# Dense projections for most keys and queries of a two-layer attention and expert kernel, with reordered loads

### Which function is being tuned?

```python
x = x + cross_attention_0(layernorm(x), ctx)      # 8 x 128 tokens of 128; ctx 8 x 128 of 96; 16 heads of 8
x = x + experts_top1(layernorm(x))                # router 128 -> 8, each expert 128 -> 512, relu^2, 512 -> 128
x = x + cross_attention_1(layernorm(x), ctx)
x = x + experts_top2_dense(layernorm(x))          # all 8 experts 128 -> 256 -> 128, two gates a token

# one attention
q = x @ Wq + bq;  k = ctx @ Wk + bk;  v = ctx @ Wv + bv         # split in 16 heads of 8
out = softmax(q k^T / sqrt(8)) v @ Wo + bo
```

### What does the change do?

Only half A's keys and queries of layer 0, and half B's queries of layer 1, are still projected in the spaced form. The other keys and queries come from one dense 128 x 512 product each with one evacuation into `dense`, a view of `work`; four DMAs then spread each to its spaced place. Because those DMAs write only 8 of every 32 partitions, the rest of `k4` and `q4` is filled beforehand: half B of `k4` with the negated shift rows on VectorE, half B of `q4` with zeros on GpSimd, and the shift rows of half A of `q4` are zeroed by a DMA ahead of layer 1. TensorE also multiplies constants: twelve products of `ones` before the first data, six fillers in steps 0 to 3, 5 and 6 of layer 0, and two products before the last transposes ahead of the experts. The context and x are loaded in halves, the query weights by ScalarE's queue; `fc` is loaded in eight slices and `xs` zeroed into the slots in four parts between the row shifts of layer 0; b2 is loaded earlier; in layer 1 the gather of the second half is issued behind the first row shift. The clearing of `vaug` moves behind the first statistics, and ScalarE runs one activation on a constant before its first data.

```diff
@@ -46,8 +46,8 @@
 LN_EPS = 1e-5
 
 
-A_COLS = dict(wk=512, wv=128, bk=4, bv=1, bq=4, wq=512)
-R_COLS = dict(wo0=128, bo0=128, rw=8, wk=512, wv=128, wq=512, bq=4, bk=4, bv=1, wo1=128, bo1=128,
+A_COLS = dict(wk=512, wv=128, bk=4, bv=1, bq=4, wq=512, wkd=128, bkd=1, wqd=128, bqd=1)
+R_COLS = dict(wo0=128, bo0=128, rw=8, wk=128, wv=128, wq=128, bq=1, wq4=512, bq4=4, bk=1, bv=1, wo1=128, bo1=128,
...
@@ -216,12 +226,10 @@
         O_T.update({17: 5, 19: 6, 21: 7})
         A_T = {10: 0, 12: 1, 14: 2, 15: 3, 17: 4, 18: 5, 20: 6, 22: 7}
         grouped = lambda n: n % 2 == 0 and n <= 2 * B
-        Q_STEP = {4: (4,), 5: (5,), 6: (6, 7)}
-        QS = lambda layer, i: 4 * layer + i
         FLIP = 2 * (1 - LAG % 2)
-        K_BANK = [[0, 1, 2, 3, 4, 5, 6, 3], [0, 2, 1, 2, 3, 4, 5, 0]]
+        K_BANK = [[0, 1, 2, 3, 4], [0, 1]]
         S_BANK = lambda layer, j: j if layer == 1 and j < 6 else j % 3
-        Q_BANK = [[5, 6, 7, 3], [2, 6, 7, 0]]
+        Q_BANK = [[5, 6, 7, 3], [2]]
         V_BANK = [[5, 6], [7, 6]]
         LN_BANK = [[4, 4], [1, 2], [0, None], [0, 6]]
         LG_BANK = (1, 7)
...
+        FILL = {0: 256, 1: 512, 2: 256, 3: 512, 5: 512, 6: 512}
...
@@ -259,32 +267,68 @@
 
         @block.sync
         def _(sp):
-            sp.dma_start(ctxT[:], ctx_in).then_inc(s_ctx, 16)
+            sp.dma_start(ctxT[:, 0:512], ctx_in[:, 0:512]).then_inc(s_ctx[0], 16)
             sp.dma_start(wa[:, 0:A_FIRST], wa_in[:, 0:A_FIRST]).then_inc(s_wa, 16)
-            sp.dma_start(wa[:, A_FIRST:A_N], wa_in[:, A_FIRST:A_N]).then_inc(s_wq, 16)
+            sp.dma_start(xr[:, HB:B, :], x_in.rearrange("(b t) d -> t b d", t=L)[:, HB:B, :]).then_inc(s_x[1], 16)
+            sp.dma_start(ctxT[:, 512:1024], ctx_in[:, 512:1024]).then_inc(s_ctx[1], 16)
             sp.dma_start(wr[:], wr_in).then_inc(s_wr, 16)
             sp.dma_start(proj[:], proj_in).then_inc(s_fc, 16)
 
-            sp.wait_ge(pool_const, CONSTS)
-            sp.wait_ge(tok_base, 1)
-            for h in range(2):
-                sp.dma_start(slots_x[h].rearrange("(t p) d -> p t d", p=P),
-                             xs[:, HT * h:HT * h + HT, :]).then_inc(s_zero, 16)
-
-            sp.dma_start(fc[:], fc_in).then_inc(s_fc, 16)
+            def zero_slots(h, lo, hi):
+                sp.dma_start(slots_x[h].rearrange("(p t) d -> p t d", p=P)[:, lo:hi, :],
+                             xs[:, HT * h + lo:HT * h + hi, :]).then_inc(s_zero, 16)
 
             def shift_rows(layer):
                 for b in range(B):
                     sp.wait_ge(m_sb, BB(layer, b))
                     sp.dma_start(q4[DH:P:32, :, L * b:L * b + L], mT[:, b % TRR, :]).then_inc(t_row[b % TRR], 16)
+                    if layer == 1 and b == 0:
+                        outputs_in(1)
+                        sp.wait_ge(fc_rdy, TILES)
+                        sp.wait_ge(yt_ps, TILES)
                     if layer == 1 and b >= 1:
                         expert_weights(b - 1)
+                    if layer == 0 and b == 1:
+                        sp.wait_ge(q_fill, 1)
+                        sp.wait_ge(b_done, ring_no(0, "q"))
+                        spread(q4, 3, 1, qb_in)
+                    if layer == 0:
+                        sp.dma_start(fc[:, b, :], fc_in[:, b, :]).then_inc(s_fc, 16)
+                    if layer == 0 and 2 <= b < 6:
+                        if b == 2:
+                            sp.wait_ge(pool_const, CONSTS)
+                            sp.wait_ge(tok_base, 1)
+                        zero_slots(b // 4, *((0, 6) if b % 2 == 0 else (6, HT)))
 
             def expert_weights(e):
                 sp.dma_start(w1[:, e, :], w1_in[:, e, :]).then_inc(s_w12[e], 16)
                 sp.dma_start(w2[:, e], w2_in[:, e]).then_inc(s_w12[e], 16)
 
+            def keys_in(h):
+                sp.wait_ge(k_sb, 5 + h + 1)
+                if h == 1:
+                    sp.wait_ge(st_ps, 4 * B)
+                spread(k4, h, h, k_in[h])
+
+            def queries_in():
+                sp.wait_ge(q_sb, 5)
+                spread(q4, 2, 0, q_in)
+
+            def spread(dst, i, h, landed):
+                for g in range(4):
+                    sp.dma_start(dst[32 * g:32 * g + DH, :, 512 * h:512 * h + 512],
+                                 dense[32 * g:32 * g + 32, i, :]).then_inc(landed, 16)
+
+            sp.wait_ge(k_fill, 1)
+            sp.wait_ge(k_sb, 5)
+            spread(k4, 1, 1, kb_in)
             shift_rows(0)
+            sp.dma_start(b2[:], b2_in).then_inc(s_b2, 16)
+            keys_in(0)
+            keys_in(1)
+            sp.wait_ge(zero_rdy, 1)
+            sp.dma_start(q4[DH:P:32, :, 0:N // 2], zero_rows[:]).then_inc(q_zeroed, 16)
+
             def slots_in(h):
                 sp.wait_ge(scattered[h], 16 * HB)
                 for i, (lo, hi) in enumerate(XS_PARTS):
...
@@ -300,10 +344,7 @@
             slots_in(0)
             slots_in(1)
             outputs_in(0)
-            outputs_in(1)
-            sp.dma_start(b2[:], b2_in).then_inc(s_b2, 16)
-            sp.wait_ge(fc_rdy, TILES)
-            sp.wait_ge(yt_ps, TILES)
+            queries_in()
             shift_rows(1)
             expert_weights(E - 1)
             for half in range(2):
...
@@ -358,8 +393,17 @@
                                         wcol(layer, "bo").unsqueeze(1).to_broadcast([P, 4, D]),
                                         ALU.add).then_inc(bo_added, 1)
 
+            pool.wait_ge(pool_const, 2)
             rsqrt(0, 0)
+            link(nc.gpsimd.memset(earlier[:], float(P)))
+            nc.gpsimd.affine_select(out=earlier[:], in_=earlier[:], pattern=[[1, E], [-1, E], [0, HB]],
+                                    compare_op=ALU.is_gt, fill=0.0, base=0, channel_multiplier=0).then_inc(pool_const, 1)
+            link(nc.gpsimd.memset(ones_bf[:], 1.0))
+            link(nc.gpsimd.affine_select(out=before[:], in_=ones_bf[:], pattern=[[1, P]], compare_op=ALU.is_gt,
+                                         fill=0.0, base=0, channel_multiplier=-1))
             rsqrt(0, 1)
+            nc.gpsimd.memset(q4[:, :, 512:1024], 0.0).then_inc(q_fill, 1)
+            nc.gpsimd.memset(zero_rows[:], 0.0).then_inc(zero_rdy, 1)
             add_bo(0, 0)
             add_bo(0, 1)
...
@@ -407,7 +451,10 @@
 
         @block.scalar
         def _(act):
-            act.dma_start(xr[:], x_in.rearrange("(b t) d -> t b d", t=L)).then_inc(s_x, 16)
+            act.dma_start(xr[:, 0:HB, :], x_in.rearrange("(b t) d -> t b d", t=L)[:, 0:HB, :]).then_inc(s_x[0], 16)
+            act.dma_start(wa[:, A_FIRST:A_N], wa_in[:, A_FIRST:A_N]).then_inc(s_wq, 16)
+            act.wait_ge(ones_rdy, 1)
...
@@ -431,12 +478,25 @@
                 act.wait_ge(lg_ps, 2)
                 nc.scalar.activation(xT[:, 512:1024], ps[:, ring_at(1, "ln"), :], ACT.Copy).then_inc(b_done, 1)
 
-            def keys_evac(layer, i):
-                act.wait_ge(k_ps, 8 * layer + i + 1)
-                half, k = divmod(i, 4)
-                nc.scalar.activation(k4[:, k, 512 * half:512 * half + 512], ps[:, K_BANK[layer][i], :], ACT.Identity,
-                                     bias=bk4[:, layer, k:k + 1],
-                                     accum_out=qk_sums[:, i:i + 1] if layer else None).then_inc(k_sb, 1)
+            def keys_evac(i):
+                act.wait_ge(k_ps, i + 1)
+                nc.scalar.activation(k4[:, i, 0:512], ps[:, K_BANK[0][i], :], ACT.Identity,
+                                     bias=bk4[:, i:i + 1]).then_inc(k_sb, 1)
+
+            def second_keys_evac():
+                act.wait_ge(k_ps, 5)
+                nc.scalar.activation(dense[:, 1, :], ps[:, K_BANK[0][4], :], ACT.Identity,
+                                     bias=wcol(0, "bkd")).then_inc(k_sb, 1)
+
+            def second_queries_evac():
+                act.wait_ge(q_ps, 5)
+                nc.scalar.activation(dense[:, 3, :], ps[:, ring_at(0, "q"), :], ACT.Identity,
+                                     bias=wcol(0, "bqd")).then_inc(b_done, 1)
+
+            def dense_keys_evac(half):
+                act.wait_ge(k_ps, 5 + half + 1)
+                nc.scalar.activation(dense[:, half, :], ps[:, K_BANK[1][half], :], ACT.Identity, bias=wcol(1, "bk"),
+                                     accum_out=qk_sums[:, half:half + 1]).then_inc(k_sb, 1)
 
             def values_evac(half):
                 act.wait_ge(v_ps, 2 + half + 1)
...
@@ -529,11 +588,12 @@
 
             act.wait_ge(s_wa, 16)
             act.wait_ge(dve_const, 1)
+            for i in range(3):
+                keys_evac(i)
+            ln_evac(0, 0)
+            keys_evac(3)
             for i in range(4):
-                keys_evac(0, i)
-            ln_evac(0, 0)
-            for i in range(4):
-                queries_evac(0, i)
+                queries_evac(i)
             attention(0)
 
             def fc_copy(t):
...
@@ -812,26 +870,28 @@
                 place_slots(h)
 
 
-            link(nc.vector.memset(vaug[:], 0.0))
```

(170 more changed lines are left out.)

84 lines of the change are left out of this document (44 added, 40 removed).

### What did one profiled run look like?

How to read it: one execution, slowest core, us unless ns; L and a number is a source line. 1 busy time by engine, 2 the same in 40 slices (tenths; PEclk the granted TensorE clock), 3 DMA queues, 4 the chain that set the end, 5 groups by cost and what they waited for, 6 DMA issues and landing times.

```text
span 263.8 us, 6659 instructions
## 1 busy us (share of the span) xinstructions
PE 231.2 (88%) x2506; PEld 178.0 (67%) x2506; DVE 164.8 (62%) x521; ACT 125.1 (47%) x239; POOL 67.3 (25%) x91
## 2 busy tenths in 40 slices
PE   0979989999996993999999657999988999999993
PEld 0335757776755982999887545677865877777773
DVE  5823746776544572345853676297754896679994
ACT  0464276565574352356575014765546436544440
POOL 8510000001061065245534134275551010000000
PEclk9999999999999599599999856999999999999998
DMA  7999300000014003302110121113120000000101
GB/s 215 437 196 236 138 2 7 5 5 4 2 40 110 2 31 94 90 30 67 37 32 21 49 94 46 40 49 82 47 80 1 0 2 0 0 2 2 40 0 42
DMA packets 13503, 15.69 MB, mean 59 GB/s; under 512 B 1120, under 2 KB 12128, under 8 KB 13216
## 3 DMA queue, kind: packets, MB, share of 16 engines
q1 hardware_dynamic: 11472, 12.77, 17.2%
q0 software_dynamic: 960, 1.97, 2.3%
q10 hardware_dynamic: 1040, 0.52, 0.8%
HBM read 11.18 MB, written 3.95 MB: 57 GB/s over the span
## 4 chain that ended last, share of the span: by engine, by line
PE 74%; DVE 12%; issue 5%; DMA 4%; ACT 2%; another core or an unknown queue 1%; POOL 1%; DVEq 0%; SPq 0%; ACTq 0%
PE ps L1014 12%; PE ps L1187 11%; PE ps L1175 10%; PE ps L1259 7%; PE ps L1249 7%; PE ps L924 6%; PE ps L1054 6%; DVE mx L631 5%; PE ps L1022 4%; PE ps L944 3%; DMA wa<-in_wa 2%; PE ps L978 2%; DMA q<-mT 1%; PE ps L1068 1%; PE ps L937 1%
## 5 line engine op out<-in xcount | busy, mean ns | idle before, releaser
L631 DVE TENSOR_REDUCE mx<-ps 128x4 f32<-128x512 f32 x64 | 41.1, 685 | 31.4 <-PE ps L1014 31.4
L472 ACT ACTIVATE PT<-ps 128x512 f32<-128x512 f32 x64 | 35.9, 590 | 35.6 <-PE ps L1022 35.6
L1014 PE MATMUL ps<-k,q 32*128 32x128 f32 x512 | 39.6, 301 | 8.4 <-DVE mx L631 6.1
L1014 PEld LDWEIGHTS ps<-k,q 32*128 32x128 f32 x512 | 34.0, 203 | 18.9 <-DVE mx L631 15.0
L1022 PE MATMUL ps<-q,k 32*128 32x128 f32 x512 | 39.9, 297 | 0.0
L1022 PEld LDWEIGHTS ps<-q,k 32*128 32x128 f32 x512 | 33.5, 199 | 1.9 <-issue 1.7
L1187 PEld LDWEIGHTS ps<-proj,work 128*128 128x128 f32 x256 | 30.7, 192 | 5.7 <-issue 5.7
L578 ACT ACTIVATE work<-ps,fc 128x512 f32<-128x512 f32 x32 | 21.5, 687 | 24.0 <-PE ps L1175 22.5
L1259 PE MATMUL ps<-proj,work 128*128 x176 | 26.8, 301 | 5.3 <-DVE ys L850 5.2
L1187 PE MATMUL ps<-proj,work 128*128 128x128 f32 x256 | 31.1, 275 | 0.0
L376 POOL DMA_INDIRECT moe_y<-ys,tok_i x22 | 21.6, 981 | 37.2 <-DVE ys L850 23.3
(11 more groups left out here) (144 smaller groups left out, 302.6 us busy)
## 6 DMA issues: line engine op xcount, KB each, us to landing
proj<-in_proj SPq DMA_DIRECT2D x1, 2048.0 KB, 11.9
fc<-in_fc SPq DMA_DIRECT2D x1, 2048.0 KB, 19.5
slots_x<-xs SPq DMA_DIRECT2D x2, 709.5 KB, 17.5
fc<-in_w SPq DMA_DIRECT2D x8, 129.0 KB, 2.3
proj<-in_w SPq DMA_DIRECT2D x8, 128.0 KB, 2.5
wr<-in_wr SPq DMA_DIRECT2D x1, 848.5 KB, 7.6
xs<-slots_x SPq DMA_DIRECT2D x2, 322.5 KB, 3.5
xs<-slots_x SPq DMA_DIRECT2D x2, 258.0 KB, 2.9
```

Of the source, the lines that this page charges most:

```text
L472: nc.scalar.activation(PT[:, j % PTR, :], ps[:, ring_at(layer, ("st", j)), :], ACT.Exp, scale=SCALE).then_inc(b_done, 1)
L631: nc.vector.tensor_reduce(mx[:, b, 4 * g:4 * g + 4], ps[:, S_BANK(layer, j), :].rearrange("p (k m) -> p k m", m=M), axis=AX, op=ALU.max).t ...
L1014: ins = mm(ps[:, S_BANK(layer, 2 * n + i), P * k:P * k + P], q4[r:r + 32, k, L * b:L * b + L], k4[r:r + 32, k, M * b:M * b + M], start=Tru ...
```

### What were the times without the change?

| | us |
|---|---|
| median of 3 runs | 263.82 (262.57 to 269.75) |
| the profiled execution's own time | 265.66 |
| its span | 263.8 |
| PE (TensorE matmul) busy | 231.2 (88%) |
| DVE (VectorE) busy | 164.8 (62%) |
| ACT (ScalarE) busy | 125.1 (47%) |
| POOL (GpSimd) busy | 67.3 (25%) |

### Did it help?

The kernel now needs 1.6% less time.

| | before | after |
|---|---|---|
| median, us | 265.54 (10 runs) | 261.79 (10 runs) |
| lowest to highest, us | 262.57 to 269.75 | 258.86 to 267.58 |
| the profiled execution's own time, us | 265.66 | 260.71 |
| its span, us | 263.8 | 258.9 |
| its mean granted clock | 0.945 | 0.934 |

The ratio of the times is 0.9843, with a 95% interval of 0.9791 to 0.9894: the kernel is 1.6% faster, which is about 4.1 us of the 263.8 from which the forecast started. The medians of the table differ by 3.8 us, the two profiled executions by 4.9. The forecast was 252.6. Executions that ran over 1.5% longer than the shortest of their kernel are left out of every ratio.

A forecast was written before the change was run, and what follows sets the result against it. The prediction took TensorE to bound the stages the change touches, except where a latency hides its work. Its terms, 3.5 + 1.7 + 1.8 + 1.5 + 2.1 + 0.6 = 11.2 us, led from 263.8 to 252.6 us, range 248.5 to 257.5.

The forecast's parts named there:

- The start: Start of the kernel: most key projection passes at the later price, about 2.5 us; halved loads and weight queue, perhaps 1; together 3.5.
- Steps 0 to 7 of layer 0: Layer 0, given as steps 0 to 6: key and query projections shrink, fillers take most of it back; 1.7 us kept.
- The fillers were read as pure cost: Layer 0, steps 0 to 6: fillers of 256 and 512 columns, at 0.4 and 0.9 us, take most of the saving back.
- the row's transfer has the queue to itself: Layer 0, steps 0 to 6: the row's transfer of 3.51 us gets the queue to itself; no separate gain given.
- a wait put at nothing: Layer 0, steps 0 to 6: the fillers fill the wait for the row's transfer of 3.51 us.
- late spreads as the way to the other side: Layer 0 step 8 and layer 1's start: spreading transfers land some 3 us late each, clock falls, 3 us; about 261; within 2%, 0.08.
- The end of layer 0: End of layer 0: eight key projections of layer 1 become two; only those before step 20 count; 1.8 us.
- two of the key projections taken out lie on the chain of waits: End of layer 0: two of about 0.9 to 1.06 us lie on the chain; later ones hide behind other latencies.
- The experts, forecast 1.5: Experts, 84.4 to 98.0 at granted clock 0.75: two extra products may hold it at full; 1.5 us, half the possible gain.
- Dense queries, forecast 2.1: Near 137: four query products of 0.86 us become one, and a tile falls back on about 2.0 us; 2.1 us.
- The start of layer 1: Layer 1's first row is no longer issued behind the second gather and b2; 0.6 us.

### Why was the prediction wrong?

The kernel became 4.1 us faster, not 11.2. The direction held; the range, 248.5 to 257.5, did not. The main cause of the shortfall is that three terms failed: in the profiled executions 10.4 us were gained, close to the 11.2 forecast, and 5.6 us were lost again, 3.0 at step 8 of layer 0, for which the sum had no term, 1.1 at the end of layer 0, where it had a gain of 1.8, and 1.5 at the start of layer 1, where it had a gain of 0.6.

The gain that is left hangs on two parts of the change that save no work. One is the loads issued late and in slices, so that the first row shift (the 8 KB transfer of a batch's row maxima) lands early: with fc and the zeroing of the slots issued whole and early again, that row took 10.73 us and the kernel was at 1.0075 of the kernel before instead of 0.9843. The other is the products of constants: without the eight later ones the kernel was at 1.0001, and TensorE's mean granted clock was 0.900 and 0.919 in the two executions behind that ratio, instead of 0.931 to 0.947. Term by term, in the profiled executions:

- The start, forecast at 3.5 us from key projections at full speed and smaller first loads: 4.3, and the split held too. The forecast gave 2.5 us to the twelve products of constants and 1 to the smaller loads; without the twelve products the key projections took 6.04 us instead of 3.67, the first score came 2.6 us later, and the kernel was at 0.9899. What was missing is the condition. Put into the kernel before, the same products brought the first score 2.2 us forward and the kernel nothing (1.0044): the first row shift met fc's load and landed only 0.5 us earlier, and the clock was down for longer over the first expert tiles.
- Steps 0 to 7 of layer 0, forecast 1.7: 1.1, so the term was a little large. The fillers were read as pure cost. That holds only while the clock stays up: without them it fell at 19.2 us for 15 us, and step 4's first exponential came 3.4 us later.
- Step 8 of layer 0: the sum had nothing, 3.0 were lost. The step that failed is the statement that the row's transfer has the queue to itself, and with it a wait put at nothing. The first batch's row held nothing up. The third batch's row was issued at 33.69, behind four spreading transfers and a 256 KB slice of fc and ahead of another slice and a 387 KB zeroing, and landed at 37.43; TensorE stood still from 36.0 to 37.8, after which the clock was at half for 3 us. With the slices and the zeroing issued later, the row took 2.67 us instead of 3.74, the clock stayed full, and step 9 came 2.4 us earlier; the kernel was at 0.9707 by the two shorter of its four runs, and at 0.981 by the median of all four. Half of the 2.4 us is the shorter wait and half the clock. The clock's half is not in every execution: in another whose code is the same up to there, the clock did not fall at this wait, and the stretch from step 7 to step 9 took 5.7 us, against 7.1 here, 4.8 with the loads issued later and 4.1 before. The prediction had named late spreads as the way to the other side, and gave them no part of its sum.
- The end of layer 0, forecast 1.8: 1.1 lost. The step that failed is that two of the key projections taken out lie on the chain of waits and so count. They were on the chain only because TensorE had no gap there. Beside them ran a second chain almost as long, from value products over VectorE and ScalarE to the transposes and back, and it sets the pace: from step 9's exponentials to the last output projection the stage took 32.6 us before, 32.7 without the products, and 32.5 with four of them put back. The gaps that the missing products left then let the clock fall at 72.3, and the output projection took 2.05 us instead of 1.05. With products put back it took 1.05, and the lower level lay over the first expert tiles instead: tile 15 came 2.3 us later.
- The experts, forecast 1.5 for the clock over the first tiles, halved out of caution: 3.6. The tiles begin at full clock, but the reason given, that the two extra products ahead of them may hold it, is not what the runs show. Without these two and the six fillers the tiles ran at half speed for 16.9 us; with the two in place and products put back at the end of layer 0, they ran at half speed again from 81.6 to 88.0. In the kernel after the low stretch had come and gone before the tiles, at 72.3 to 80.0. There it cost 1.0 us in the output projection; over the first four tiles it had cost the kernel before 2.2 (8.45 us from the first activation to the fourth, against 6.27). Part of this gain is thus luck, since it comes from where the clock fell. Dense queries, forecast 2.1: 1.4.
- The start of layer 1, forecast 0.6: 1.5 lost. The early row was right as far as it went: step 4's first exponential came 8.4 us ahead of the kernel before. Then VectorE, which takes maxima in order, waited for the second gather, issued behind that row, and added it; the kernel before had done that add while TensorE waited for the row. At step 6 the lead was 6.9, still 0.5 more than at the first score. The half B queries then took 5.66 us instead of 3.70, at a granted clock of 0.50, and that took 2.0 us, from 6.9 to 4.9, which is more than the whole loss. The sum had no term for the clock here. In a run in which the clock was full again before these queries they took 3.70. Neither was tested by a run of its own. The clock is down in this stretch for 13.8 us before and 17.1 after, for 10.4 with the loads out of step 8's way and 16.7 to 17.5 in the five other kernels; what sets this length stays open, and with it this share of the loss.

The mean granted clock of the executions behind the ratios fell from 0.948 (twelve of the kernel before) to 0.938 (ten of the kernel after), which is 27.6 and 32.2 us at the lower level. At the slope of 0.33 us per us found in the kernel after, that is an estimate of 1.5 us (1.0 and 1.9 at the slopes of 0.22 and 0.41 of two other kernels). It is no further loss but the clock's part in the losses above. The Trainium skill, in "TensorE: Matmul & The Clock Gate", section "Part 1: The HAM clock gate", describes this gate: the array runs at 1.2 GHz when it has been idle and at 2.4 GHz after sustained work. The traces agree on the two levels, with granted clocks of 0.50 and 1.00 and the same output projection at 2.05 and 1.05 us. Over the first key projections the rows show 1.00 in both kernels, and there only the passes of 0.82 and 0.46 us tell the levels apart.

### What carries over to other kernels?

A chain of waits that runs through an engine without a gap does not show that its work is what binds; look for the second chain beside it before pricing what is taken away. When work leaves TensorE, ask in the same breath what keeps its clock up: here, without eight products of 0.4 to 1.1 us each, it was down for 15 us near the start and for 17 us around the first expert tiles. And judge such products by where the clock falls instead, since four more of them only moved the fall into the next stage. A start that comes earlier meets transfers that do not: lay every small transfer that the critical path waits for against the large ones on its queue at the new time, and not only at the old.

### What did the hardware show that was not expected?

- The clock fell without any long gap. In the kernel after it fell at 72.3 us with TensorE busy for 8.28 of the last 10.3 us, the longest gap before it being 1.0 us (71.48 to 72.48), in which it fell. Without the fillers it fell at 19.2, after 13.6 us with 11.13 busy, where the kernel after, with 10.92 busy in the same stretch and fillers from 16.4 on, kept it. Once down it stayed so for 3 to 17 us, mostly with TensorE busy; without the fillers it stayed down from 19.2 to 33.9 with TensorE busy for 14.22 of 15.00 us.
- A row shift of 8 KB took 2.67 us from issue in one place and 10.73 in another, by what shared its queue. The Trainium skill, in "DMA: Bandwidth & Descriptors", section "Queues, rings and completion order", says that a queue's descriptors are consumed in ring order on each DMA engine. The rows agree: behind fc's whole load (issued at 12.73, 19.0 us to landing) the row landed at 33.12, 1.4 us after fc, and with no slice of fc ahead of it a row landed after 2.67 us.
- Twelve products added to an otherwise unchanged kernel, in time that was idle, made it 0.4% slower, with an interval (1.0010 to 1.0079) clear of 1. No run shows why.
